# A graph network on one core: the weighted sum's first loads, conversions and x stores move ahead of its stage boundary, and low halves are shared out 18 to 9

### What is the reference?

```python
edge_index = jnp.stack([src, dst])                      # 50000 edges, 3125 nodes, 96 features
x = _layernorm(x + _L0_gnn_ref(x, edge_index))          # 16 propagation steps
x = _layernorm(x + _L1_gnn_ref(x, W0, b0, W1, b1, W2, b2, src, dst))   # "sage": 2 layers
x = _layernorm(x + _L2_gnn_ref(x, edge_index, edge_weight))            # the weighted sum
x = _layernorm(x + _L3_gnn_ref(x, edge_index, edge_attr_32, ...))      # 2 edge convolutions

def _L2_gnn_ref(X, edge_index, edge_weight):
    dst, src = (edge_index[0], edge_index[1])
    messages = edge_weight[:, None] * X[src]
    return jax.ops.segment_sum(messages, dst, num_segments=X.shape[0])
```

### Which lines change?

The buffers that the weighted sum and later stages use are now placed by hand at the start of the count matrix's memory (`placed`), while the sage stage is still open. Once the last product with the count matrix is done, SyncE loads strips 0 and 1, the small inputs of the next stages, and strip 2. ScalarE makes the high halves of strips 0 and 1 around the last norms and stores x in two parts. In the weighted sum, GpSimd makes its part of the low half for strip 0 too, ahead of the gather of the carried rows. Its part is 9 blocks of 27 for every strip (before: 6, and none of strip 0). TensorE takes the 25 node blocks of strip 0, high and low, before it waits for the carried rows. Small pieces of VectorE's work come one strip later. The diff, cut to its core:

```diff
-BY_POOL, POOL_FROM = 6, 1
+BY_POOL, AHEAD = 9, 3
+def placed(nc, at):
+    end = [at]
+    def take(name, shape, dtype):
+        count = 2 if dtype == F16 else 4
+        for n in shape[1:]:
+            count *= n
+        start = end[0]
+        end[0] += -(-count // 32) * 32
+        return nc.alloc_sbuf_tensor_at(name, shape, dtype, offset=start)
+    return take, end
 # sage, sync
             sp.wait_ge(wl, 14 * 16)
+            strips = d.mt.rearrange("(o p k c) -> p o k c", p=P, k=MB, c=P)
+            sp.wait_ge(prod, 2 * NB)
+            for o in range(2):
+                sp.dma_start(m.strips[:, o, :, :], strips[:, o, :, :]).then_inc(m.fetched[o], 16)
+            sp.dma_start(m.srcti[:], d.src_t.rearrange("t e -> (t e)").rearrange("(p c) -> p c", p=P)).then_inc(m.stl, 16)
+            sp.dma_start(m.dsti[:], d.dst_s).then_inc(m.eld, 16)
+            for k in range(2):
...
+            sp.dma_start(m.srci[:], d.src_s).then_inc(m.wld, 16)
+            for o in range(2, AHEAD):
+                sp.dma_start(m.strips[:, o, :, :], strips[:, o, :, :]).then_inc(m.fetched[o], 16)
 # sage, scalar
+            def strip_high(o):
+                a.wait_ge(m.fetched[o], 16)
+                nc.scalar.activation(m.whi[:, o, :, :], m.strips[:, o, :, :], ACT.Copy).then_inc(m.high, 1)
+            def store_x(g, z):
+                a.wait_ge(xn, z)
+                rows = slice(g * ENDS, z * ENDS)
+                a.dma_start(d.xt.rearrange("(i p) f -> p i f", p=P)[:, rows, :], m.x[:, rows, :]).then_inc(m.xst, 16)
...
                         square_root(nc, a, m, roots + (g if layer == 0 else 2 * g) + 1, m.st2[:], ends(g))
+                        if layer == 1 and g == NEND - 1:
+                            strip_high(0)
+                            store_x(0, g)
...
                         square_root(nc, a, m, roots + 2 * g + 2, m.st2[:], ends(g))
+                        if g == NEND - 1:
+                            store_x(g, NEND)
+                            strip_high(1)
 # sage, vector
                         do(nc.vector.tensor_tensor(m.x[:, blk, :], y[:, blk, :], bc_last(m.st2[:, blk], D), ALU.mult))
+                        v.sem_inc(xn, 1)
 # weighted sum, sync
-            for o in range(NB):
+            for o in range(AHEAD, NB):
...
-                if o == 0:
-                    sp.dma_start(d.xt.rearrange("(i p) f -> p i f", p=P), m.x[:]).then_inc(xst, 16)
 # weighted sum, gpsimd
-            g.wait_ge(xst, 16)
+            low_half(0)
+            g.wait_ge(xst, 32)
             for q in range(PARTS):
                 nc.gpsimd.indirect_dma_start(far[:, q, :], None, d.xt,
                                              bass.IndirectOffsetOnAxis(m.carried[:, q:q + 1], 0)).then_inc(farg, 16)
             g.wait_ge(farg, 16 * PARTS)
-            for o in range(POOL_FROM, NB):
+            for o in range(1, NB):
+                low_half(o)
 # weighted sum, scalar
-            a.dma_start(dsti[:], d.dst_s).then_inc(eld, 16)
-            a.dma_start(srcti[:], d.src_t.rearrange("t e -> (t e)").rearrange("(p c) -> p c", p=P)).then_inc(stl, 16)
-            for k in range(2):
...
             for g in range(NEND):
                 nc.scalar.activation(xp[:, blocks(g), 0:D], m.x[:, blocks(g), :], ACT.Copy, scale=XSCALE).then_inc(xhigh, 1)
-            for o in range(NB + rows_at + 1):
+            a.wait_ge(farg, 16 * PARTS)
+            nc.scalar.activation(xp[:, NB:MB, 0:D], far[:], ACT.Copy, scale=XSCALE).then_inc(xhigh, 1)
+            for o in range(2, NB + rows_at + 1):
 # weighted sum, tensor
+                if o == 0:
+                    sum_blocks(o, whi, nodes, True, False)
+                    low_made(o)
+                    sum_blocks(o, wlo, nodes, False, False)
+                    pe.wait_ge(xlow, NEND + 1)
+                    sum_blocks(o, whi, carried, False, False).then_inc(highs_used, 1)
+                    sum_blocks(o, wlo, carried, False, True).then_inc(summed, 1)
```

More of the change, by code:

```diff
@@ L861, in sage @@
         mx, amx, scales = sem("y_max"), sem("y_max_all"), sem("scale_known")
-        highs, ready = sem("y_high_parts"), sem("y_parts")
+        highs, ready, xn = sem("y_high_parts"), sem("y_parts"), sem("x_normed")
         b = c.enter_context(nc.Block())
@@ L877, in _ @@
             sp.wait_ge(wl, 14 * 16)
+            strips = d.mt.rearrange("(o p k c) -> p o k c", p=P, k=MB, c=P)
[5 more added lines that the diff above has]
+            for k in range(2):
+                sp.dma_start(m.wmr[:, k, 0:D], d.Wmsg[k]).then_inc(m.wld, 16)
+                sp.dma_start(m.wmr[:, k, D:2 * D], d.Wroot[k]).then_inc(m.wld, 16)
+                for l in range(LIMBS):
+                    sp.dma_start(m.we[l * DE:(l + 1) * DE, k, :], d.Wedge[k]).then_inc(m.wld, 16)
+                sp.dma_start(m.bias[:, k, :], d.bias[k].rearrange("(a f) -> a f", a=1).to_broadcast([P, D])).then_inc(m.wld, 16)
+            sp.dma_start(m.srci[:], d.src_s).then_inc(m.wld, 16)
+            for o in range(2, AHEAD):
+                sp.dma_start(m.strips[:, o, :, :], strips[:, o, :, :]).then_inc(m.fetched[o], 16)
         @b.gpsimd
@@ L1078, in weighted_sum @@
         sb = lambda n, s, t: c.enter_context(nc.sbuf_tensor(n, s, t))
-        mt = sb("weights", [P, STRIPS_IN, MB, P], F32)
-        whi, wlo = sb("weights_high", [P, SPLITS, MB, P], F16), sb("weights_low", [P, SPLITS, MB, P], F16)
+        c.enter_context(nc.sbuf_tensor("ahead_place", [P, m.ahead], mybir.dt.uint8))
+        mt, whi, wlo = m.strips, m.whi, sb("weights_low", [P, SPLITS, MB, P], F16)
         xp = sb("x_parts", [P, MB, 2 * D], F16)
@@ L1083, in weighted_sum @@
         sq, sums = sb("sq2", [P, ENDS, D], F32), m.y
-        dsti = sb("dsti3", [P, T], I32)
+        dsti, srcti = m.dsti, m.srcti
         dstf, srcf = sb("dstf3", [P, T], F32), sb("srcf3", [P, T], F32)
@@ L1088, in weighted_sum @@
         e_end, q_end, q_start = sb("e_end", [P, NB], F32), sb("q_end", [P, NB], F32), sb("q_start", [P, NB], F32)
-        eld, wl = sem("edges_loaded3"), sem("conv_weights")
-        srcti, srct = sb("srcti", [P, T], I32), sb("srct", [P, T], F16)
-        stl, stm, sts = sem("sources_turned_loaded"), sem("sources_centred"), sem("sources_stored")
+        eld, wl, stl = m.eld, m.wld, m.stl
+        srct = sb("srct", [P, T], F16)
+        stm, sts = sem("sources_centred"), sem("sources_stored")
         rep, rowd = sem("carry_column"), sem("carry_row")
-        chain, xst = sem("l2_chain"), sem("x_stored")
-        fetched = [sem(f"strip_loaded_{r}") for r in range(STRIPS_IN)]
+        chain, xst, fetched = sem("l2_chain"), m.xst, m.fetched
         farg, xhigh, xlow = sem("carried_x_gathered"), sem("x_high_parts"), sem("x_low_parts")
-        high, low_v, low_g = sem("strip_high"), sem("strip_low_by_vector"), sem("strip_low_by_pool")
+        high, low_v, low_g = m.high, sem("strip_low_by_vector"), sem("strip_low_by_pool")
         highs_used, summed = sem("strip_high_used"), sem("strip_summed")
@@ L1106, in weighted_sum @@
         blocks = lambda g: slice(g * ENDS, (g + 1) * ENDS)
-        own = lambda o: MB - BY_POOL if o >= POOL_FROM else MB
+        own = MB - BY_POOL
         group_at = lambda o, lag: (o - lag - ENDS + 1) // ENDS if o >= lag + ENDS - 1 and (o - lag) % ENDS == ENDS - 1 else None
@@ L1114, in _ @@
             strips = d.mt.rearrange("(o p k c) -> p o k c", p=P, k=MB, c=P)
-            for o in range(NB):
+            for o in range(AHEAD, NB):
                 if o >= STRIPS_IN:
                     sp.wait_ge(low_v, o - STRIPS_IN + 1)
-                    if o - STRIPS_IN >= POOL_FROM:
-                        sp.wait_ge(low_g, o - STRIPS_IN - POOL_FROM + 1)
+                    sp.wait_ge(low_g, o - STRIPS_IN + 1)
                 sp.dma_start(mt[:, o % STRIPS_IN, :, :], strips[:, o, :, :]).then_inc(fetched[o % STRIPS_IN], 16)
-                if o == 0:
-                    sp.dma_start(d.xt.rearrange("(i p) f -> p i f", p=P), m.x[:]).then_inc(xst, 16)
                 if o == 8:
@@ L1125, in _ @@
                     sp.dma_start(d.srct.rearrange("(p c) -> p c", p=P), srct[:]).then_inc(sts, 16)
-            sp.wait_ge(xst, 16)
             sp.wait_ge(sts, 16)
@@ L1133, in _, with low_half @@
         def _(g):
-            g.wait_ge(xst, 16)
+            def low_half(o):
+                g.wait_ge(high, o + 1)
+                if o >= SPLITS:
+                    g.wait_ge(summed, o - SPLITS + 1)
+                nc.gpsimd.tensor_tensor(wlo[:, o % SPLITS, own:MB, :], mt[:, o % STRIPS_IN, own:MB, :],
+                                        whi[:, o % SPLITS, own:MB, :], ALU.subtract).then_inc(low_g, 1)
+            low_half(0)
+            g.wait_ge(xst, 32)
             for q in range(PARTS):
@@ L1220, in _ @@
                 low_parts(g)
[L1221 to L1226, removed]
             stepped = 0
@@ L1232, in _ @@
                         v.wait_ge(summed, o - SPLITS + 1)
-                    n = own(o)
```

(73 more changed lines are left out.)

### Where does the old version spend its time?

One profiled execution on the slowest core, in us unless ns is written; L12 is line 12 of the kernel. 1 busy time (PEld: TensorE's weight loads), 2 busy tenths in 40 slices (PEclk: granted clock), 3 DMA queues, 4 the chain that ended last, 5 costly groups with the idle time before them and its releaser, 6 DMA issues. The chain is left out here.

```text
span 2561.6 us, 59538 instructions
## 1 busy us (share of the span) xinstructions
PE 2067.8 (81%) x23672; PEld 1893.6 (74%) x23672; DVE 1721.5 (67%) x4700; ACT 959.7 (37%) x1236; POOL 1254.7 (49%) x1021
## 2 busy tenths in 40 slices
PE   4494569999999999997884897888887578888860
PEld 4232269999999999997883796777776567777760
DVE  8999975555555555565656995766766356776656
ACT  0395510000000000001211565887884167888720
POOL 0200057878877777750000453666665346666651
PEclk9995579999999999998986997999998679999975
DMA  3593012232323232320003882344433034334421
GB/s 130 170 408 130 1 20 25 21 30 23 29 21 31 21 30 21 30 21 14 1 1 114 319 312 69 115 129 127 126 113 114 18 97 130 120 115 133 127 73 27
DMA packets 150636, 227.45 MB, mean 89 GB/s; under 512 B 87617, under 2 KB 109793, under 8 KB 147074
## 3 DMA queue, kind: packets, MB, share of 16 engines
q1 hardware_dynamic: 70418, 186.31, 20.1%
q0 software_dynamic: 74688, 28.51, 11.8%
q10 hardware_dynamic: 5296, 9.47, 1.2%
HBM read 123.37 MB, written 100.84 MB: 88 GB/s over the span
## 5 line engine op out<-in xcount | busy, mean ns | idle before, releaser
L637 PE MATMUL ps<-parts,at 128*128 128x192 f16 x11250 | 950.6, 248 | 23.5 <-POOL at L669 13.5
L637 PEld LDWEIGHTS ps<-parts,at 128*128 128x128 f16 x11250 | 942.1, 99 | 26.3 <-issue 24.1
L1706 PE MATMUL ps<-yparts,source_onehots_c 128*128 128x192 f16 x7000 | 679.2, 249 | 118.2 <-issue 99.0
L1706 PEld LDWEIGHTS ps<-yparts,source_onehots_c 128*128 128x128 f16 x7000 | 571.7, 99 | 199.2 <-issue 176.4
L679 POOL DMA_INDIRECT weight_matrix<-w,place x392 | 609.3, 1554 | 164.8 <-issue 96.2
L1498 POOL DMA_INDIRECT messages_c<-y_table,srci_sb x504 | 503.7, 999 | 375.7 <-PE ps L1706 157.8
L1526 ACT ACTIVATE source_gaps_c<-sources_spread,unshift 128x1280 f16<-128x1280 f16 x216 | 294.6, 1364 | 19.3 <-issue 7.8
L707 ACT ACTIVATE ea_limbs<-ea_in,ea_scale 128x392 f16<-128x392 f32 x32 | 19.9, 621 | 743.3 <-DMA ea_in<-in_eaT 734.9
L767 DVE SCALAR_TENSOR_TENSOR t<-ps,coef,g 128x96 f32<-128x96 f32 x400 | 126.8, 317 | 248.8 <-PE ps L637 200.2
L1529 ACT ACTIVATE source_onehots_c<-source_gaps_c 128x1280 f16<-128x1280 f16 x216 | 274.4, 1270 | 6.9
L1630 DVE SCALAR_TENSOR_TENSOR messages_c<-messages_c,brk 128x96 f32<-128x96 f32 x784 | 250.4, 319 | 18.3 <-issue 0.2
(11 more groups left out here) (374 smaller groups left out, 1855.2 us busy)
## 6 DMA issues: line engine op xcount, KB each, us to landing
weight_matrix<-blank SPq DMA_DIRECT2D x27, 1600.0 KB
weights<-weight_matrix SPq DMA_DIRECT2D x25, 1728.0 KB
run_max<-messages_c SPq DMA_DIRECT2D x28, 960.0 KB
ea_c<-edge_limbs SPq DMA_DIRECT2D x28, 896.0 KB
edge_limbs<-ea_limbs SPq DMA_DIRECT2D x128, 98.0 KB
run_max<-messages_c SPq DMA_DIRECT2D x28, 384.0 KB
sources_spread<-sources_by_tile ACTq DMA_DIRECT2D x26, 320.0 KB
messages_c<-y_table,srci_sb POOLq DMA_INDIRECT x504
```

The source lines that it names most:

```text
L637: mm = nc.tensor.matmul(m.ps[:, bank, 0:2 * D], m.at[:, s, blk * P:(blk + 1) * P], parts[:, s, :], start=(s == 0), stop=(s == NB - 1))
L1706: return nc.tensor.matmul(m.ps[:, i // 2, at:at + 2 * D], hot[:, b, i * P:(i + 1) * P], parts[:, b, :], start=(b == 0 and i % 2 == 0), sto ...
```

### How fast was the old version?

| | us |
|---|---|
| median of 3 runs | 2561.74 |
| lowest, highest | 2560.36, 2562.26 |
| the profiled execution's own time | 2563.4 |
| its span in the trace | 2561.6 |
| busy: TensorE | 2067.8 (81%) |
| busy: VectorE | 1721.5 (67%) |
| busy: ScalarE | 959.7 (37%) |
| busy: GpSimd | 1254.7 (49%) |

### Faster or slower?

Run time stayed within half a per cent, up by 0.47%.

The changed kernel takes 2573.56 us (median of 8 runs, 2570.85 to 2574.54) against 2561.72 us for the kernel before (8 runs): ratio 1.0047, 95% interval 1.0036 to 1.0057. Its profiled execution has a span of 2570.9 us, at a granted clock of 0.908. The forecast was 2547 us, and faster.

What follows compares the result with a forecast made beforehand. The prediction took VectorE (busy 58.4 of 60 us) and strip transfers (5.4 us each) as the weighted sum's two limits; 12 us from the earlier start plus 3 us from later strips made 15, so 2547 us, range 2538 to 2555.

Steps and rivals of the forecast that it cites:

- the first term: Start of the weighted sum: loads begin some 14 us earlier, strip 1 reached near 1406 instead of 1419.7; counted 12 us.
- the second: Later strips: VectorE makes 18 blocks for 21, 0.42 us a strip, 10 us in all; transfers allow little, counted 3 us.
- The gather that was forecast to be issued near 1395 us: Start of the weighted sum: stage begins near 1390.5, gather issued near 1395, carried rows usable near 1403 after 7.9 us.
- VectorE's 18 blocks for 21: Low halves in the strip loop: saves VectorE 0.42 us a strip; GpSimd's part grows to about 3.0 us, below 5.4.
- the 1373 of the forecast: Before the stage boundary: loads can start at about 1373 us, some 14 us earlier than strip 0's 1387.50.
- The strongest other way: Strip loop: GpSimd's 9 blocks take 6.5 us instead of 5.4 over 25 strips, costing 27 us; slower overall given 0.04.

Runs made afterwards that it cites:

- all three repaired: Changed kernel plus an early two-element GpSimd subtraction, GpSimd's part back to 6 blocks, and VectorE's small pieces ahead of the carried rows' low parts: 2550.18 us, ratio 0.9954.
- The three single repairs: Changed kernel with one edit each, ratios to the kernel before: early tiny GpSimd operation 0.9995; GpSimd's part back to 6 blocks 1.0001; VectorE's small pieces first 1.0027.

### Why was the prediction wrong?

**The main cause.** The change gains its early start and loses more than that again. Against the kernel before, TensorE reaches strip 1 5.3 us sooner, counted from the last norm of the stage ahead (28.6 us instead of 33.9). Then the rest of the weighted sum takes 16.7 us longer (153.8 instead of 137.1). The difference, 11.4 us, matches the 12 us that were measured (the two profiled executions differ by 9.3 us in all, since the one of the kernel before is 2.5 us longer behind this stage). The forecast had added up 12 us from the early start and 3 us from the rest. So the first term came out 6.7 us too high, and the second had the wrong sign and was off by 19.7. Of the 16.7 us, 8.7 went with GpSimd's nine blocks and 6.4 with VectorE's small pieces, each taken back alone. Two steps of the forecast failed, with about equal weight, and a third piece of the change was left out of it.

1. **The gather that was forecast to be issued near 1395 us was issued at 1404.3.** This is the step that failed in the early start. The forecast left 4.5 us between the stage's beginning and the gather, in which GpSimd was to make its low half of strip 0. But that low half, GpSimd's first elementwise operation after its maximum over the partitions in the sage stage, started 10.4 to 10.9 us after the stage began, in four executions. In the kernel before, the same operation lay behind the gather. There it had to wait for the carried rows and the next high half in any case, and was only 2.2 us later than these. The change moved it ahead of the gather. All of the delay now ends in the carried rows, on which ScalarE waits 17.6 us with the next high half behind them, and VectorE 13.7 us. With only a two-element GpSimd operation added long before, the low half started with the stage, strip 1 was reached 10.4 us sooner, and the kernel took 0.9995 of the kernel before instead of 1.0047. The Trainium skill, "GPSIMD Engine Reference", section "Instruction dispatch", says that the first call to a freshly loaded GpSimd kernel pays for loading its code, about 6 us, with no instruction in the profile. The traces agree in kind: 6.7 us with idle transfers, 10.5 us at the stage's start. That it is code that is loaded, and why it is longer there, no run here shows.

2. **VectorE's 18 blocks for 21 were to save 3 us; the step cost some 8 us.** This is the step that failed in the rest. The forecast took VectorE's and GpSimd's parts of a low half as parallel, so that GpSimd's part would cost nothing while it stayed below a strip's 5.4 us. They run one after the other when they meet: a VectorE operation on 25 elements lasted 2.41 us instead of 0.19, to the end of GpSimd's part. At 18 and 9 blocks the two parts together take 2.54 + 2.35 = 4.89 us, at 21 and 6 blocks 2.94 + 1.63 = 4.57 us, since a block costs GpSimd 0.26 to 0.27 us and VectorE 0.14. VectorE, busy for 58 of 60 us in the middle of this stage, is given 0.4 us a strip and then waits longer than that. With 9 blocks put into the kernel before and nothing else, it took 1.0026 of its time, and the part of the stage behind strip 1's start grew by 8.4 us; with 6 blocks put back into the changed kernel that part shrank by 8.7 us and the ratio fell from 1.0047 to 1.0001. The Trainium skill, "SBUF — State Buffer", section "SBUF: two separate sides", says that the two engines share a port pair under an exclusive lock that one instruction holds to its end. The trace agrees, by the 2.41 us above.

3. **The move of VectorE's small pieces was not priced at all.** Before, they lay in time in which VectorE waited for the carried rows. In the changed kernel they stand behind the low halves of strips 1 and 2, where VectorE has no time left, and three of them last 2.4 to 2.5 us instead of 0.3 to 0.4 because GpSimd is at work. Put back, they shortened the rest of the stage by 6.4 us, and the ratio fell from 1.0047 to 1.0027, which by itself is little more than the spread of the times.

**What was right.** The loads could start long before the stage: at 1367.6, even sooner than the 1373 of the forecast, since they wait only for the last product with the count matrix, which ends near 1367.5, and the products near 1374 are others. The stage began at 1391.3 (forecast 1390.5). And with the small GpSimd operation added the rest of the start went as forecast or better: the gather was issued at 1395.2 (forecast 1395), the carried rows were on ScalarE at 1400.2 (1403), and strip 1 was reached at 1404.0 (1406). A gain is within reach: with all three repaired, which also takes back the split into 18 and 9 blocks, the kernel took 0.9954 of the kernel before, 2550.2 us against 2561.2 on the same chip. That is 11 us of the 15 forecast, of which the traces show 5.3 in this stage.

**The strongest other way**, at about 2577 us, lies near the measured 2573.6, but by luck. It feared that GpSimd's part would take 6.5 us and itself become longer than a strip's time, which it did not (median 2.7 us). What cost the time was that VectorE waits for it. The range, 2538 to 2555 us, was built without any term for one engine waiting for the other.

**Open:** why, with all three repaired, TensorE reaches strip 1 10.0 us sooner than before and yet the rest still takes 4.7 us longer than before; and where the part of that kernel's gain comes from that does not lie in this stage (4.8 of the 10.1 us by which the profiled executions differ, 3.8 of them ahead of the stage). The three single repairs shorten the stage by 23.8 us in sum, together they shorten it by 16.7. Of the 7.1 us between, 5.7 are seen: with the gather early again, the small pieces that were put back stand in the way of the carried rows. No other place for them was tried, and neither was the gather put back ahead of GpSimd's low half.

### What carries over to other kernels?

Before blocks of work are moved from VectorE to GpSimd, look in the timeline for VectorE operations that last much longer than their like and end with a GpSimd operation: if they exist, the two parts add up, and the engine that is slower per block should get few. Here six blocks of 27 were better than nine; no other share was tried. When an operation is put ahead of the one that others wait for, look for what its engine pays before its first use of that kind, shown as long idle time with no releaser; a tiny operation of the same kind in a quiet stretch takes it off the path. And small pieces of work that fill an engine's wait are free only there.

### What did the runs show of the hardware that was not expected?

GpSimd's first subtraction behind its maximum over the partitions started 6.7 and 7.1 us after it in a quiet stretch (two executions), and 10.4 to 10.9 us after the start of the stage where strips were being loaded (four executions). VectorE read the maximum 0.04 us after the end of its record, so the delay does not lie in the maximum itself. Once the delay was paid, the next subtraction, after 110 us of idle time and a barrier, started with its stage. Gathers issued by GpSimd show no such delay: in the kernel before, where the gather is the first operation behind the maximum, the profile has it released by the landing of x in device memory.

VectorE's reductions (0.65 us) and its one-input operations on one element per partition (0.15 us) kept their length beside GpSimd at work, as did an operation with one of its two inputs in PSUM (0.71 us). Conversions and one-input operations on 5 to 392 elements, and two-input operations on SBUF, stretched to GpSimd's end.
